# Output projection of a cross-attention block: from fp32 products to single-pass products of two-part operands

**Profile.** How to read it: one execution, slowest core, us unless ns; L and a number is a source line. 1 busy time by engine, 2 the same in 40 slices (tenths; PEclk the granted TensorE clock), 3 DMA queues, 4 the chain that set the end, 5 groups by cost and what they waited for, 6 DMA issues and landing times.

```text
span 1029.6 us, 17289 instructions
## 1 busy us (share of the span) xinstructions
PE 935.0 (91%) x6152; PEld 875.5 (85%) x6152; DVE 739.8 (72%) x1449; ACT 595.6 (58%) x971; POOL 325.1 (32%) x268
## 2 busy tenths in 40 slices
PE   5999999999999999999999999999999999998000
PEld 4999999999999999999999999999999999765000
DVE  6566669776877778677787668877787777513777
ACT  3465757667767658666676766766686576510000
POOL 3463543322333332333332233333223333000201
PEclk9999999999999999999999999999999999999555
DMA  9658474543455344454444335344336555540000
GB/s 271 144 132 168 98 163 75 109 92 57 99 92 94 85 72 99 88 109 76 75 95 95 88 71 108 73 95 103 65 80 131 103 132 140 120 172 1 0 0 5
DMA packets 256788, 99.74 MB, mean 97 GB/s; under 512 B 210433, under 2 KB 248193, under 8 KB 256705
## 3 DMA queue, kind: packets, MB, share of 16 engines
q1 hardware_dynamic: 256704, 98.66, 45.4%
HBM read 47.11 MB, written 0.13 MB: 46 GB/s over the span
## 4 chain that ended last, share of the span: by engine, by line
PE 85%; DVE 8%; POOL 2%; issue 2%; ACT 1%; DMA 1%; SPq 0%; DVEq 0%; POOLq 0%; ACTq 0%
PE p_kv L454 17%; PE p_kv L455 17%; PE p_kv L456 17%; PE p_s L454 5%; PE p_o L454 4%; PE p_o L456 4%; PE p_o L455 4%; PE p_s L456 4%; PE p_s L455 4%; PE p_kv L644 3%; PE p_f L498 2%; DVE tt L1260 2%; DVE sums L1264 2%; PE p_kv L584 1%; PE p_f L522 1%
## 5 line engine op out<-in xcount | busy, mean ns | idle before, releaser
L875 POOL TENSOR_TENSOR rc<-rc,rs 128x448 f32<-128x448 f32 x112 | 131.6, 1175 | 372.2 <-DVE rs L1026 372.0
L455 PE MATMUL p_kv<-wv_lo,ct_hi 128*128 128x256 f32 x784 | 221.8, 283 | 0.0
L454 PE MATMUL p_kv<-wv_hi,ct_hi 128*128 128x256 f32 x784 | 221.8, 283 | 0.0
L456 PE MATMUL p_kv<-wv_hi,ct_lo 128*128 128x256 f32 x784 | 221.7, 283 | 0.0
L880 POOL TENSOR_TENSOR kt_lo<-rc,kt_hi 128x448 fp32r<-128x448 f32 x112 | 152.8, 1364 | 151.2 <-ACT kt_hi L708 151.2
L1042 DVE SCALAR_TENSOR_TENSOR planes<-scores,planes 128x896 f16<-128x896 f32 x112 | 124.6, 1113 | 89.0 <-ACT planes L734 88.1
L454 PE MATMUL p_kv<-ct_hi,wk_hi 128*128 128x448 f32 x448 | 165.0, 368 | 5.2 <-DVE ct_lo L995 5.2
L456 PE MATMUL p_kv<-ct_hi,wk_lo 128*128 128x448 f32 x448 | 164.4, 367 | 0.0
L455 PE MATMUL p_kv<-ct_lo,wk_hi 128*128 128x448 f32 x448 | 164.3, 367 | 0.0
L1058 DVE CUSTOM_DVE_ANT_0 scores<-p_s,mask_sb,n_run 128x896 f32<-128x896 f32 x112 | 128.7, 1149 | 46.2 <-PE p_s L456 44.9
L454 PEld LDWEIGHTS p_kv<-wv_hi,ct_hi 128*128 128x128 f32 x784 | 150.3, 192 | 0.5
(11 more groups left out here) (142 smaller groups left out, 1705.1 us busy)
## 6 DMA issues: line engine op xcount, KB each, us to landing
ctx_raw<-in_ctxT SPq DMA_DIRECT2D x49, 256.0 KB, 3.6
stage<-in_wq SPq DMA_DIRECT2D x16, 512.0 KB, 6.4
turned<-planes SPq DMA_TRANSPOSE x224, 3.0
cos_sb<-in_cosT SPq DMA_DIRECT2D x7, 448.0 KB, 3.7
sin_sb<-in_sinT SPq DMA_DIRECT2D x7, 448.0 KB, 5.3
mask_sb<-in_mask SPq DMA_DIRECT2D x14, 224.0 KB, 3.7
wo_ct<-in_wo SPq DMA_DIRECT2D x1, 2304.0 KB, 13.6
stage<-in_wk SPq DMA_DIRECT2D x4, 512.0 KB, 3.7
```

Source lines behind the costliest of these rows:

```text
L454: nc.tensor.matmul(out, w_hi, x_hi, start=start, stop=False)
L455: nc.tensor.matmul(out, w_hi, x_lo, start=False, stop=False)
L456: return nc.tensor.matmul(out, w_lo, x_hi, start=False, stop=stop)
L875: nc.gpsimd.tensor_tensor(rc[:, i % 2, 0:HB], rc[:, i % 2, 0:HB], rs[:, i % 2, 0:HB], ALU.add).then_inc(k_rotated, 1)
```

**Old kernel.**

- time, median of 3 runs (lowest to highest): 1031.24 us (1031.12 to 1031.69)
- time of the profiled execution, and its span: 1031.36 us, 1029.6 us
- PE busy (share of the span): 935.0 us (91%)
- PEld busy: 875.5 us (85%)
- DVE busy: 739.8 us (72%)
- ACT busy: 595.6 us (58%)
- POOL busy: 325.1 us (32%)
- chain that ended last, by engine: PE 85%, DVE 8%, POOL 2%, issue 2%

**Reference program.**

```python
# 64 query tokens, 6272 context tokens, width 512; 32 query heads over 8 key/value heads of 128
q = rope((layernorm(x) @ wq)); k = rope(ctx @ wk); v = ctx @ wv
attn = softmax(q @ k.T / sqrt(128) + mask)
out = (attn @ v).reshape(64, 32 * 128)      # the sums
x = x + out @ wo                            # wo is 4096 x 512: the output projection
x = x + gelu(layernorm(x) @ ((w1.T @ w2.T) * smask) + b2)
x = x + ffn(layernorm(x))                   # 4 streams, Sinkhorn of 50 rounds on 4x4 per token
```

**Modification.**

- `project_out` forms for each query head two fp32r products of 128 stationary and 512 moving columns into one bank: high part of `wo`, then low part. The stationary columns are the high parts of the head's sums (64 columns) beside their low parts (64 columns), in the new tiles `acc2`. The upper and lower 64 rows of the result are added afterwards by VectorE, with a second copy of x loaded in partitions 64 to 127.
- ScalarE makes the high parts of `wo` (7 pieces) and of the sums, VectorE the low parts; GpSimd makes the low parts of the first two pieces of `wo`.
- The pieces of `wo` are cut and placed anew (keys, queries, tables and weights whose use is over give the room), and loaded at other points of the queue.
- The reciprocal of the row sums, their spread and the normalisation of the first four heads move into the last slot, ahead of the last product of w1 and w2. The last head's weighted sum stands behind query head 17 (before: behind 3).
- The result comes as one group of 512 columns with one signal, no longer as two halves.

```diff
-        wo_v = [place("wo_v_hi", [P, DC, 2, D], F32, R_WV_HI), place("wo_v_lo", [P, DC, 2, D], F32, R_WV_LO)]
-        wo_raw = place("wo_raw", [P, 7, D], F32, R_RAW)
-        wo_part = [wo_raw[:, 0:4, :], wo_raw[:, 4:7, :]]
-        wo_part += [wo_v[k][:, :, half, :] for half in range(2) for k in range(2)]
-        wo_part += [place("wo_ct", [P, 9, D], F32, R_CT_HI)[:, :, :]]
-        WO_FIRST = [0, 4, 7, 11, 15, 19, 23, 32]
-        WO_PARTS = len(wo_part)
-        assert R_CT_LO == R_CT_HI + 4 * 7 * D
...
+
+        def both(name, shape, where):
+            return place(name, shape, F32, where), place(name + "_lo", shape, F32R, where)
+
+        WO_FIRST = [0, 4, 7, 11, 18, 25, 29, 32]
+        WO_PARTS = len(WO_FIRST) - 1
+        wo_early = both("wo_early", [P, 7, D], R_RAW)
+        wo_wv = both("wo_wv", [P, DC, 2, D], R_WV_HI)
+        wo_ct = both("wo_ct", [P, 7, D], R_CT_HI)
+        wo_kt = both("wo_kt", [P, 7, D], R_KT)
+        wo_rope = both("wo_rope", [P, 4, D], R_ROPE)
+        wo_wk = both("wo_wk", [P, DC, 2, D], R_WK_HI)
+        wo_raw, wo_lo = ([early[:, 0:4, :], early[:, 4:7, :], wv[:, :, 1, :], ct[:, :, :], kt[:, :, :], rope[:, :, :],
+                          wk[:, 0:3, 1, :]]
+                         for early, wv, ct, kt, rope, wk in zip(wo_early, wo_wv, wo_ct, wo_kt, wo_rope, wo_wk))
+        wo_hi_wv = [place("wo_hi_wv0", [P, DC, 2, D], F32R, R_WV_HI), place("wo_hi_wv1", [P, DC, 2, D], F32R, R_WV_LO)]
+        wo_hi_wk = [place("wo_hi_wk0", [P, DC, 2, D], F32R, R_WK_HI), place("wo_hi_wk1", [P, DC, 2, D], F32R, R_WK_LO)]
+        wo_hi = [wo_hi_wv[0][:, :, 0, :], wo_hi_wv[1][:, 0:3, 0, :], wo_hi_wv[1][:, :, 1, :],
+                 place("wo_hi_ct", [P, 7, D], F32R, R_CT_LO)[:, :, :], place("wo_hi_qt", [P, 7, D], F32R, R_QT)[:, :, :],
+                 wo_hi_wk[0][:, :, 0, :], wo_hi_wk[1][:, 0:3, 0, :]]
...
+        ACC2_AT = [R_ACC - 8192 + 2048 * k for k in range(4)] + [R_WV_LO + 3 * 4096, R_QT + 7 * 2048, R_ACC, R_ACC + 2048]
+        acc2 = [place(f"acc2_{k}", [P, 4, 2, TOK], F32R, at) for k, at in enumerate(ACC2_AT)]
...
-        x_sb = sb("x_sb", [TOK, D])
+        x_sb = sb("x_sb", [P, D])
...
-            sp.dma_start(x_sb[:, :], A["x"]).then_inc(x_loaded, 16)
+            sp.dma_start(x_sb[0:TOK, :], A["x"]).then_inc(x_loaded, 16)
...
+            sp.dma_start(x_sb[TOK:P, :], A["x"]).then_inc(x_loaded, 16)
...
             sp.wait_ge(ctx_hi_ready, KT * NB)
             sp.wait_ge(ctx_lo_ready, KT * NB)
             for h in range(HKV):
+                if h == HKV - 1:
+                    sp.wait_ge(v_projected, 16 * NB)
+                    load_wo(2)
+                    load_wo(3)
                 for i in range(2):
                     turn_probs(HKV * (NB - 1) + h, i)
+                    if (h, i) == (HKV - 1, 0):
+                        sp.wait_ge(scores_ready, 16 * NB)
+                        load_wo(4)
                 if h < 2:
                     load_wo(h)
                 elif h == 2:
@@ -431,15 +463,14 @@
                     sp.dma_start(w1_sb, A["w1"].rearrange("(c p) n -> p c n", p=P)).then_inc(w12_loaded, 16)
                 elif h == 3:
                     sp.dma_start(w2t_sb, A["w2t"].rearrange("(c p) n -> p c n", p=P)).then_inc(w12_loaded, 16)
-                elif h < 6:
-                    sp.wait_ge(v_projected, 16 * NB - 8)
-                    load_wo(h - 2)
                 elif h == 6:
                     sp.wait_ge(k_projected, 16 * NB)
                     sp.dma_start(smask_sb, A["smask"].rearrange("(c p) n -> p c n", p=P)).then_inc(smask_loaded, 16)
-            sp.wait_ge(v_projected, 16 * NB)
-            for i in range(4, WO_PARTS):
-                load_wo(i)
+            sp.wait_ge(scores_masked, 16 * NB)
+            sp.wait_ge(k_lo_ready, 16 * NB)
+            load_wo(5)
+            sp.wait_ge(dve_step, DVE_MIXED)
+            load_wo(6)
...
             for i in range(2 + s, VPIECES):
+                if last and (g, s, i) == (UNITS - 1, 1, VPIECES - 1):
+                    for k in range(2):
+                        pe_inverse(pe, k)
                 fill(i)
...
-            def project_out(first, end, which=(0, 1)):
+            def project_out(first, end):
 
                 for hq in range(first, end):
                     i = max(j for j in range(WO_PARTS) if WO_FIRST[j] <= hq)
                     if hq == 0:
-                        pe.wait_ge(dve_step, DVE_MIX + 4)
+                        pe.wait_ge(dve_step, DVE_MIX + 1)
                     if hq == WO_FIRST[i]:
-                        pe.wait_ge(wo_loaded[i], 16)
-                    if hq % 8 == 0:
-                        pe.wait_ge(acc_normal, hq // 8 + 1)
-                    for k in which:
-                        last = nc.tensor.matmul(p_kv[k][0:TOK, 0:D // 2], acc[:, hq // 4, (hq % 4) * TOK:(hq % 4 + 1) * TOK],
-                                                wo_part[i][:, hq - WO_FIRST[i], halves()[k]], start=(hq == 0),
-                                                stop=(hq == HQ - 1))
+                        pe.wait_ge(wo_lo_ready[i], 1)
+                    if hq % 4 == 0:
+                        pe.wait_ge(acc_lo_ready, hq // 4 + 1)
+                    sums = acc2[hq // 4][:, hq % 4, :, :].rearrange("p s t -> p (s t)")
+                    nc.tensor.matmul(p_kv[0][:, :], sums, wo_hi[i][:, hq - WO_FIRST[i], :], start=(hq == 0), stop=False)
+                    last = nc.tensor.matmul(p_kv[0][:, :], sums, wo_lo[i][:, hq - WO_FIRST[i], :], start=False,
+                                            stop=(hq == HQ - 1))
                 return last
 
             h = 8 * NB - 1
@@ -651,17 +686,12 @@
             pe.wait_ge(factor_ready, 2 * h + 2)
             pe.wait_ge(acc_scaled, h)
             pe_spread(pe, h, 1, UNITS - 1, fac)
-            inv_spread_pair(0)
-            inv_spread_pair(1)
-            project_out(0, 4)
+            pe_inverse(pe, 2)
+            pe_inverse(pe, 3)
+            project_out(0, 18)
             pe_pv(pe, h, 1, 0, v_count)
             pe_pv(pe, h, 1, 1, v_count)
-            inv_spread_pair(2)
-            project_out(4, 8)
-            inv_spread_pair(3)
-            project_out(8, 24)
-            for k in range(2):
-                project_out(24, HQ, (k,)).then_inc(pe_step, 1)
+            project_out(18, HQ).then_inc(pe_step, 1)
             keep_awake(20)
 
             def transpose_rows(src):
...
+
+        def act_wo_hi(act, i):
+            act.wait_ge(wo_loaded[i], 16)
+            if i < 2:
+                act.wait_ge(v_projected, 16 * NB - 8)
+            elif i < 4:
+                act.wait_ge(v_projected, 16 * NB)
+            elif i == 4:
+                act.wait_ge(scores_ready, 16 * NB)
+            else:
+                act.wait_ge(pe_step, PE_XNT + VPIECES)
+            nc.scalar.activation(wo_hi[i], wo_raw[i], ACT.Copy).then_inc(wo_hi_ready[i], 1)
+
+        def act_acc_hi(act, k):
+            act.wait_ge(acc_normal, k + 1)
+            if k == 3:
+                act.wait_ge(acc_lo_ready, 2)
+            for n in range(2 * k, 2 * k + 2):
+                nc.scalar.activation(acc2[n][:, :, 0, :], acc[:, n, :].rearrange("p (r t) -> p r t", t=TOK), ACT.Copy
+                                     ).then_inc(acc_hi_ready, 1)
...
                     act_pt(act, h, 0)
                     act_v_hi(act, b, g, 3)
+                    if last and g == 2:
+                        act_wo_hi(act, 1)
...
+                    if last and g == UNITS - 1:
+                        act_wo_hi(act, 2)
+                        act_acc_hi(act, 0)
+                        act_acc_hi(act, 1)
+                        act_wo_hi(act, 3)
                     act_pt(act, h, 0)
                     keys(2)
+                    if last and g == 1:
+                        act_wo_hi(act, 0)
...
             act_block(NB - 1, last=True)
+            act_acc_hi(act, 2)
+            act_wo_hi(act, 4)
             act_pt(act, 8 * NB - 1, 1)
+            act_wo_hi(act, 5)
+            act_wo_hi(act, 6)
+            act_acc_hi(act, 3)
...
+            def wo_low(i):
+                pool.wait_ge(wo_hi_ready[i], 1)
+                nc.gpsimd.tensor_tensor(wo_lo[i], wo_raw[i], wo_hi[i].bitcast(F32), ALU.subtract).then_inc(wo_lo_ready[i], 1)
+
...
+                if b == NB - 1 and g >= 2:
+                    wo_low(g - 2)
...
+            def wo_low(i):
+                dve.wait_ge(wo_hi_ready[i], 1)
+                nc.vector.tensor_tensor(wo_lo[i], wo_raw[i], wo_hi[i].bitcast(F32), ALU.subtract).then_inc(wo_lo_ready[i], 1)
+
+            def acc_normalise(k):
+
+                dve.wait_ge(inv_spread, k + 1)
+                dve.wait_ge(acc_added, min(8 * (NB - 1) + 2 * k + 2, 8 * NB))
+                nc.vector.tensor_tensor(acc[:, 2 * k:2 * k + 2, :], acc[:, 2 * k:2 * k + 2, :],
+                                        p_s[:, k % 2, :].rearrange("p (h n) -> p h n", h=2), ALU.mult).then_inc(acc_normal, 1)
+
+            def acc_low(k):
```

(75 more changed lines are left out.)

**Outcome.** Change in run time: -1.1%.

| | before | after |
|---|---|---|
| time, median (lowest to highest) | 1031.31 us (1031.12 to 1031.69, 4 runs) | 1019.73 us (1019.0 to 1020.21, 4 runs) |
| ratio to before, 95% interval | | 0.9888 (0.9874 to 0.9903) |
| span of the profiled execution | 1029.6 us | 1017.8 us |
| PE, DVE, ACT, POOL busy | 935.0, 739.8, 595.6, 325.1 us | 923.4, 758.4, 612.4, 333.5 us |

The kernel is 1.1% faster, 11.6 us by the medians and 11.8 us by the spans. The share of the chain on TensorE, 85%, is the same on both pages; only the stretches show where the time went.

What follows compares the result with a forecast made beforehand. TensorE was taken to bound the kernel around the projection, with the split chain setting the projection's end. 13 us earlier, less 1.4, made about 12 us of 1031.24: forecast 1019.4 us, range 1017.0 to 1023.5.

Steps and rivals of the forecast that it cites:

- the output projection's products cost half on TensorE: Output projection on TensorE: 64 single-pass products of 512 columns replace 64 fp32 ones, 28.2 to 14.8 us, 13.4 us less.
- The longer way behind the projection: Behind the projection: two adds of 512 columns and statistics no longer half hidden add about 1.4 us.
- What sets the end of the projection: Projection's end: the split chain on ScalarE and VectorE sets it at 925 to 926 us, not TensorE alone at 921.
- The granted clock: Projection: pauses for splits halve TensorE's clock, 14.8 us become 29.6, tail products double, about 1034 us; chance of slower 0.03.
- Splits in the earlier slots: Earlier slots: splits and GpSimd's low parts should fit into idle time, at a cost under 1 us.

**Why the prediction was right: the sum held, two of its terms were off.**

Forecast were 1019.4 us, 12 us less than before; measured were 1019.73 us. The forecast's own terms, 13 us less 1.4, make 11.6 us, which it rounded up to 12.

- **Main cause: the output projection's products cost half on TensorE.** The forecast took them from 28.2 to 14.8 us, from 0.44 us for an fp32 product of 256 columns and 0.23 us for a single-pass one of 512. In the traces the new products start 0.23 us apart, and the projection fell from 31.74 to 18.58 us. That is 13.2 us less, of which the other stretches gave back 1.4, so that the whole kernel gained 11.8. The products themselves fell from 28.0 to 15.0 us. With the products alone put back to fp32, the kernel took 1029.89 us and the projection 29.98 us; so order, loads and earlier reciprocals give at most 1.4 us by themselves. The Trainium skill, "FP8 and Floating Point Precision", section "TensorE Precision Notes", says that true fp32 takes four passes through the array; two single passes over 512 columns are then half of the work of four. The traces agree: without the 2.5 us of the last head's weighted sum, which both contain, and, in the changed kernel, the wait of 1.1 us, the 29.98 and 18.58 us are 27.5 and 15.0.
- **The longer way behind the projection.** Forecast: 1.4 us for two adds of 512 columns and statistics that nothing hides. Measured: 1.47 us from the end of the projection to the copy of the transposed xn. Right.
- **What sets the end of the projection: this step failed.** The forecast had TensorE alone ready at 921 us and the chain of splits (high parts on ScalarE, low parts on VectorE), with the projection ending at 925 to 926 us, in charge: 4 to 5 us of waiting. The end came at 926.1 us, but the 921 us are about the start of the projection plus 14.8 us of products and leave no room for the 2.5 us of the last head's weighted sum, which stands inside. TensorE worked through nearly the whole stretch and waited for a low part only 1.10 us; with one low part of wo left out on VectorE the wait was gone and the projection took 17.18 us instead of 18.58. So the splits cost 1.4 us, and TensorE's own work sets the rest. Two slips met, too little work on TensorE and too much waiting; that they nearly cancelled is luck. The splits themselves came near the forecast: for a piece of seven heads 3.2 us on ScalarE and 3.9 us on VectorE, forecast 3.4 and 3.9, although the 0.93 and 1.09 us for 896 elements that it started from give 3.7 and 4.4 in proportion; the last low part was ready at 924.27 us, forecast 923.5, and its first use came at 924.96 us, without a wait.
- **The granted clock: the mechanism was named, its place and size were not in the sum.** The forecast saw a fall to half during the projection, which would cost some 15 us, as the way to the other side. In the projection the clock stayed at full speed. It fell behind it, in both traces of the changed kernel, after 1.92 us of idle time: 0.60 of full speed on average from 930 to 934 us, in steps of half a microsecond 1.00 until 930.5 and 0.50 from 931.0 to 934.0 us, the levels of 2.4 and 1.2 GHz; and the product with the mixed weight took 1.55 us longer from copy to add. With 18 more dummy transposes the stretch was 2.55 us instead of 4.11; but it was 2.56 us as well in three variants that had the idle time and not the added transposes, so the idle time alone does not make the clock fall, and that the transposes prevent it is not shown.
- **Two terms were missed.** The tensors that moved to other places in SBUF make the slots 0.95 us longer (kernel before with only the places changed: 1032.66 us). The Sinkhorn loop, unchanged in its operations, is 1.31 us shorter (63.70 instead of 65.01 us). With 1.55 us more for the clock and 0.59 us less at the very end these unpriced terms add up to only 0.6 us; that they nearly cancel is luck, and part of why the time came within 0.3 us of the forecast.
- **Splits in the earlier slots.** Forecast: under 1 us. Measured: none that shows, since from one slot of the first block to the last slot of all it takes as long with the places changed alone (745.11 us) as with the whole change (745.10 us).

**What to carry to other kernels.**

Where TensorE bounds a stretch and an operand has few stationary columns, high and low parts side by side as stationary columns turn an fp32 product into two single-pass ones; here a query head cost 0.47 us instead of 0.88, and the gain is that of the products, as long as the splits lie under them. Before an engine's list of work is called the limit, count the work of both engines to the end, with everything that stands inside the stretch. When work behind a stretch no longer overlaps it, look at what TensorE does meanwhile: in both traces of the changed kernel the longer way cost 1.47 us and the granted clock that fell behind it another 1.55 us.

**What was not expected of the hardware.**

- After the same idle time of 1.92 us the granted clock fell in both traces of the changed kernel and in none of the three variants (products in fp32, one low part on GpSimd, one left out), where the next product with the mixed weight kept 1.78 us instead of about 3.0. The Trainium skill, "TensorE: Matmul & The Clock Gate", section "What's actually happening", calls the number of slow products run-variable because the watched window runs freely; the spread of this kernel's times, 1017.48 to 1020.21 us in eight runs, suits it, and so do the ten times of the kernel with fp32 products, seven from 1029.24 to 1030.01 us and three from 1031.04 to 1031.53 us; but no run here tells whether the phase is the cause.
- While GpSimd ran a subtraction of 2048 elements, two of VectorE's subtractions of 256 elements, both inputs in SBUF, took 2.18 us instead of 0.75. A multiplication of 512 elements with one input in PSUM took 0.69 us as ever.
- Other places in SBUF for keys, queries, mask and rotation tables alone made the slots 0.95 us longer over 745 us. Products of 448 columns started 0.205 instead of 0.203 us apart, in the changed kernel and in the one with only the places changed. Which of the tensors does it was not tried.
- The same loop of Sinkhorn rounds took 65.0 us in both kernels with VectorE's instructions of before and 63.7 us in all six traces with those of the change, its own edits included. From the start of a turn's last operation to that of the next turn's first it was 0.52 and 0.40 us, 0.7 us over six such steps. The other 0.6 us lie in the first turn, while GpSimd works on the same core: in the kernel before, an operation of VectorE that began at 956.93 us, 0.02 us behind one of GpSimd (956.91 us, 1.03 us), took 1.04 us; in the changed kernel the same operation began at 946.87 us, 0.14 us ahead of GpSimd's (947.01 us), and took 0.17 us, and the next one, at 947.48 us with GpSimd's still running, 0.60 us; the three slow ones behind them took 0.90, 0.74 and 0.90 us in both kernels. Why VectorE came later in the kernel before, and why the steps between turns are shorter, no run tells; that the place of the loop among the instructions decides it was only argued. The two rows of the kernel before:

```profile
956.91 1.03 POOL L930 TENSOR_TENSOR t<-xf,gg 64x512 f32<-64x512 f32 x1
956.93 1.04 DVE L1260 TENSOR_TENSOR tt<-kk,uu 64x16 f32<-64x16 f32 x1 [0.19 <-DVE uu L1267]
```
